# Four of the eight block quads of the second output projection by seven products instead of eight, with its row sums on VectorE and part of its row multiplications on GpSimd

**Profile.** The page is one execution under the profiler, slowest core; times in us unless marked ns, Lnnn a source line. Parts: engine busy times, 40 slices in busy tenths (PEclk is TensorE's granted clock), DMA queues, the critical chain, the costliest instruction groups (busy, mean ns, idle before and its releaser), DMA issues.

```text
span 1146.2 us, 20188 instructions; the slowest of 8 cores (1137.3 to 1146.2 us)
## 1 busy us (share of the span) xinstructions
PE 1094.3 (95%) x5790; PEld 525.2 (46%) x5790; DVE 733.0 (64%) x1155; ACT 506.2 (44%) x1116; POOL 351.7 (31%) x400
## 2 busy tenths in 40 slices
PE   3889999999999999899999999999999999999997
PEld 1434544444444555444444444555544444444443
DVE  4548884445444578596676765877887455556854
ACT  4648531222235866644554425999810014342000
POOL 0003221111112323321111203666534454432543
PEclk9998999999999999999999999999999999999999
DMA  8899767877869676579999989764436789442542
GB/s 257 194 236 229 154 169 137 169 136 137 154 129 221 166 154 147 106 135 218 194 190 206 174 175 239 155 141 88 131 130 198 212 200 224 76 130 100 177 155 92
DMA packets 74074, 190.19 MB, mean 166 GB/s; under 512 B 8944, under 2 KB 16112, under 8 KB 71152
## 3 DMA queue, kind: packets, MB, share of 16 engines
q0 software_dynamic: 27648, 67.12, 37.5%
q1 hardware_dynamic: 45888, 121.69, 34.6%
q10 hardware_dynamic: 432, 0.10, 0.0%
HBM read 225.54 MB, written 30.44 MB: 223 GB/s over the span
## 4 chain that ended last, share of the span: by engine, by line
PE 83%; DMA 6%; DVE 4%; issue 3%; ACT 2%; SPq 1%; POOL 0%; DVEq 0%; ACTq 0%; POOLq 0%
PE mm L954 33%; PE mm L1013 14%; PE sc L1013 9%; PE mm L1063 5%; PE sc L1063 5%; PE tr L1013 4%; DMA KV<-x 4%; PE av L1013 4%; PE tr L1063 3%; PE av L1063 2%; DMA G<-wf 1%; PE av L1116 1%; PE sc L1088 1%; PE tr L1103 1%; DMA a<-R 1%
## 5 line engine op out<-in xcount | busy, mean ns | idle before, releaser
L954 PE MATMUL mm<-R,W 128*128 128x512 bf16 x2048 | 455.9, 380 | 0.4 <-ACT R L1634 0.4
L954 PEld LDWEIGHTS mm<-R,W 128*128 128x128 f16 x2048 | 197.2, 98 | 225.8 <-issue 2.4
L1013 PE MATMUL mm<-R,W 128*128 128x512 bf16 x544 | 122.1, 379 | 3.0 <-DVE E L1298 2.0
L1733 ACT ACTIVATE G<-sc,nmax 128x128 f16<-128x128 f32 x256 | 90.7, 367 | 50.7 <-DVE nmax L1378 50.7
L1853 POOL TENSOR_TENSOR G<-G,rsum 128x512 f16<-128x512 f16 x64 | 68.4, 1069 | 140.0 <-DVE rsum L1387 138.4
L1885 POOL TENSOR_TENSOR KV<-KV,G 128x512 f32<-128x512 f32 x51 | 67.0, 1313 | 98.0 <-DVE G L1490 70.5
L1013 PE MATMUL sc<-R,W 128*128 128x512 bf16 x408 | 92.0, 379 | 0.0
L1013 PEld LDWEIGHTS mm<-R,W 128*128 128x128 f16 x544 | 52.9, 98 | 66.5 <-issue 3.7
L1836 POOL DMA_DIRECT2D W<-wv x54 | 28.5, 528 | 155.3 <-PE mm L1013 57.5
L1063 PE MATMUL mm<-R,W 128*128 128x512 bf16 x320 | 72.3, 379 | 0.0
L1063 PE MATMUL sc<-R,W 128*128 128x512 bf16 x288 | 66.1, 379 | 2.4 <-DVE R L1448 2.4
(11 more groups left out here) (191 smaller groups left out, 1614.1 us busy)
## 6 DMA issues: line engine op xcount, KB each, us to landing
W<-wq POOLq DMA_DIRECT2D x32, 512.0 KB, 7.9
W<-wo POOLq DMA_DIRECT2D x32, 512.0 KB, 7.2
G<-wf SPq DMA_DIRECT2D x29, 512.0 KB, 7.4
KV<-x SPq DMA_DIRECT2D x14, 1024.0 KB, 17.9
W<-wfq SPq DMA_DIRECT2D x28, 512.0 KB, 4.1
W<-wv POOLq DMA_DIRECT2D x54, 256.0 KB, 7.2
W<-wk POOLq DMA_DIRECT2D x52, 256.0 KB, 7.2
KV<-xr SPq DMA_DIRECT2D x52, 256.0 KB, 4.8
```

The lines of the kernel that those rows point to most:

```text
L954: m = e.matmul(mm[mm_bank(n)][:], wt, mov, start=(c == 0), stop=(c == KC - 1))
L1013: last_ = e.matmul(bank, factor(h, r, kind)[:, c * 128:(c + 1) * 128], mov, start=(c == 0 and m in (1, 2, 5)), stop=(c == 7), skip_group_c ...
L1733: m = e.activation(Abuf[b % 3][:, j * 128:(j + 1) * 128], sc[b % 2][:, j * 128:(j + 1) * 128], AF.Exp, bias=nmax[:, n % 4, j:j + 1], accum ...
```

**Old kernel.**

- median of 3 runs: 1147.74 us (1146.0 to 1178.28)
- the profiled execution, its own time: 1147.79 us
- its span, slowest of 8 cores: 1146.2 us (1137.3 to 1146.2)
- granted TensorE clock of the cores: 0.993 to 0.998
- TensorE busy: 1094.3 us (95%)
- VectorE busy: 733.0 us (64%)
- ScalarE busy: 506.2 us (44%)
- GpSimd busy: 351.7 us (31%)
- plain projections' matmuls (line 954): 2048 of 5790, 512 of them in the second output projection
- chain that ended last: TensorE 83%, DMA 6%, VectorE 4%, issue 3%

**Reference program.**

```python
x = L0_attn_x                                  # (2, 8192, 2048) float32
xn = layernorm(x)
q, k, v = xn @ wq.T, xn @ wk.T, xn @ wv.T      # 16 heads of 128, rope on q and k
w = softmax(einsum('bshd,bstd->bsht', q, k) / sqrt(128))   # heads against heads, in each token
attn = einsum('bsht,bstd->bshd', w, v) @ wo.T
# ternary feed-forward layer
w_scale = mean(abs(weight))
w_quant = clip(round(weight / w_scale), -1, 1)
a_scale = max(abs(xn), axis=-1)
x_quant = clip(round(xn * (127 / a_scale)), -127, 127)
ffn = einsum('bsi,oi->bso', x_quant, w_quant) * (w_scale * (a_scale / 127))
return x + attn + ffn
```

**Modification.** The last four of the eight block quads of half 1's output projection become a stage of their own (SP), between the 16 plain groups that are left and the feed-forward stage: 28 products of 8 matmuls in place of 16 groups of 16. For these, VectorE makes 20 sums of weights (128x1024 in float16, five in each quad) and 20 sums of token blocks (128x1024, sixteen beside the plain groups and four in the feed-forward stage of half 0). ScalarE copies one product of each quad to SBUF, VectorE adds the others, and GpSimd adds the part that two tiles share to both. The 32 tiles of the feed-forward input are no longer made one to a group: 20 go beside the 16 plain groups and 12 beside the first products of the new stage. GpSimd does the row multiplication of 14 of them after its own addition; VectorE keeps 18. The loads of residual tiles are ordered by use, all ahead of the feed-forward weight loads in SyncE's queue.

```diff
@@ -29,12 +29,12 @@
...
 MASKED = -1.0e30
 INV_SQRT_HD = float(1.0 / np.sqrt(np.float32(128.0)))
-SQ, SK, SV, SF, SO = range(5)
+SQ, SK, SV, SF, SO, SP = range(6)
 STAGES = [(0, SQ), (0, SK), (0, SV), (1, SQ), (1, SK), (1, SV),
-          (0, SO), (0, SF), (1, SO), (1, SF)]
+          (0, SO), (0, SF), (1, SO), (1, SP), (1, SF)]
 ATT_STAGE = {(1, SQ): 0, (0, SO): 1}
@@ -84,6 +84,13 @@
 NQ = NOB // 2
 NPP = 7 * NQ
+NST = 4
+NPL = 8 - NST
+NPT = 4 * NPL
+OBS1 = [r + 8 * i for r in range(NPL) for i in range(2)]
+O_ORDER = (2, 5, 1, 3, 4, 6, 7)
 def products(r):
@@ -101,6 +108,10 @@
...
     elif _st in (SK, SV):
         GROUPS += [(_h, _st, q, 0) for q in range(NPP)]
+    elif _st == SP:
+        GROUPS += [(_h, SP, q, 0) for q in range(7 * NST)]
+    elif (_h, _st) == (1, SO):
+        GROUPS += [(_h, SO, ob, t) for ob in OBS1 for t in range(2)]
     elif (_h, _st) in ATT_STAGE:
         GROUPS += [(_h, _st, ob, t) for t in range(2) for ob in range(4)]
@@ -121,6 +132,11 @@
 def at(h, r, m):
     return INDEX[h, SK if r < NQ else SV, 7 * (r % NQ) + products(r).index(m), 0]
+def o_at(i, m):
+    return INDEX[1, SP, 7 * i + O_ORDER.index(m), 0]
 def quad_of(n):
@@ -167,8 +183,17 @@
...
                 _held[_s][_p] = (_h, _r, _kind)
                 _free[_s][_p] = at(_h, _r, {"w22": 4, "w21": 6, "w11": 3, "w12": 7}[_kind])
+    elif _st == SP:
+        for _i in range(2 * NST):
+            _s = min(range(NW), key=lambda k: max(_free[k]))
+            UNITS.append((_h, _st, _i))
+            PLACE.append((_s, 0))
+            FREED.append(max(_free[_s]))
+            READ_BY.append(_held[_s])
+            _held[_s] = [None, None]
+            _free[_s] = [o_at(_i // 2, 7)] * 2
     else:
-        for _i in range(NPROD // 4 if _st == SF else NOB):
+        for _i in range(NPROD // 4) if _st == SF else OBS1 if (_h, _st) == (1, SO) else range(NOB):
             _s = min(range(NW), key=lambda k: max(_free[k]))
             UNITS.append((_h, _st, _i))
@@ -181,6 +206,8 @@
 def unit(h, st, ob):
+    if (h, st) == (1, SO):
+        return BASE[h, st] + OBS1.index(ob)
     return BASE[h, st] + (ob // 4 if st == SF else ob)
@@ -206,7 +233,7 @@
...
     else:
         ON_ACT.append(_st == SQ and _n % 2 == 0)
-    if _st in (SF, SK, SV):
+    if _st in (SF, SK, SV) or _st == SP and O_ORDER[_ob % 7] in (2, 5, 1):
         EVICTED.append(None)
     elif ON_ACT[-1]:
@@ -268,6 +295,34 @@
 TILE_AT = [[2 * ob + t for gh, gs, ob, t in GROUPS if (gh, gs) == (h, SO)] for h in range(2)]
+TILE_AT[1] += [s for r in range(NPL, 8) for s in (2 * r + 1, 2 * r + 16, 2 * r + 17, 2 * r)]
+AHEAD_O = {}
+for _i in range(NST):
+    _g = o_at(_i, 2)
+    for _kind, _back in (("s2", 3), ("s5", 2), ("s1", 1), ("s6", 0), ("s7", -1)):
+        AHEAD_O.setdefault(_g - _back, []).append((_kind, _i))
+NAHEAD = NPT * 5 // 4
+CENTRE_AT = {}
+for _s in range(32):
+    _n = first(1, SO) + (_s * 4 // 5 if _s < NAHEAD else NPT + (_s - NAHEAD) * (7 * NST - 6) // (32 - NAHEAD))
+    CENTRE_AT.setdefault(_n, []).append(_s)
+SCALE_AT = {_n + 1: _l for _n, _l in CENTRE_AT.items()}
+CLIP_AT = {_n + 2: _l for _n, _l in CENTRE_AT.items()}
+ON_POOL = [s for s in range(32) if (s % 2 == 1 if s < NAHEAD else (s - NAHEAD) % 3 == 1)]
+O_TOKENS = [(m, k) for m in (3, 4, 6, 7) for k in range(4)]
+O_TOKENS_AT = {}
+for _i, _mk in enumerate(O_TOKENS):
+    O_TOKENS_AT.setdefault(first(1, SO) + _i * NPT // 17, []).append(_mk)
+for _k in range(4):
+    O_TOKENS_AT[first(0, SF) + 30 + 4 * _k] = [(1, _k)]
 SCORES_AT = {at(h, 2 * NQ - 1, (3, 6)[b]): (h, b) for h in range(2) for b in range(2)}
 ROW_MAX_AT = {at(h, 2 * NQ - 1, (4, 7)[b]): (h, b) for h in range(2) for b in range(2)}
@@ -435,6 +490,8 @@
...
     v_wq = sem("v_wq")
     v_ev = sem("v_ev")
+    g_dq = sem("g_dq")
+    g_fo = sem("g_fo")
     a_c2 = sem("a_c2")
     v_e = sem("v_e")
@@ -535,6 +592,63 @@
         at = k * 4096 + c * 512
         return XS[h][:, at:at + 512]
+    OBANKS = [(sc[0][:], sc[1][:]), (tr[:].bitcast(F32), av[:]), (mm[0][:], mm[1][:])]
+    O_SPARE = [KVf[:, 6656 + 512 * i:7168 + 512 * i] for i in range(3)]
+    O_SPARE += [VH[:, 6656 + 512 * i:7168 + 512 * i] for i in range(3)]
+    s1_o = [S[:, 512 * i:512 * (i + 1)].bitcast(WEIGHTS) for i in range(2)]
+    NKV = 4 * NQ
+    def o_pair(i):
+        return (i - NST) % 3
+    def o_evicted(i, m):
+        return EVICTED[o_at(i, m)]
+    def o_last(p):
+        return max(i for i in range(NST) if o_pair(i) == p)
+    def attended(i, t, c, count=1):
+        of = QA[1][:].rearrange("p (b h u) -> p b h u", h=H, u=32)[
+            :, t * 16:(t + 1) * 16, 8 * i + c:8 * i + c + count, :]
+        return of if count > 1 else of[:, :, 0, :]
+    def o_sum(m, k):
+        if m == 1:
+            return O_SPARE[k].bitcast(TOKENS)
+        at_ = (6, 7, 3, 4).index(m) * 4096 + k * 1024
+        return R[2][:, at_:at_ + 1024]
+    def o_weights(i, kind):
+        u = BASE[1, SP] + 2 * i + (kind[1:] in ("11", "12", "7"))
+        part = 1024 if kind in ("w22", "w12", "s7") else 0
+        return W16[PLACE[u][0]][:, part:part + 1024]
+    def o_raw_in(i, kind):
+        u = BASE[1, SP] + 2 * i + (kind in ("w11", "w12"))
+        return d_w[PLACE[u][0]][0], 16 * LOADS[u]
+    def o_factor(i, kind):
+        if kind in ("s2", "s5"):
+            return O_SPARE[4 + (kind == "s5")].bitcast(WEIGHTS)
+        if kind == "s1":
+            return s1_o[i % 2]
+        return o_weights(i, kind)
+    def o_scaled(h, s):
+        if h == 0:
+            return v_dq, s + 1
+        done = sum(k in ON_POOL for k in range(s + 1))
+        return (g_dq, done) if s in ON_POOL else (v_dq, 33 + s - done)
     KBANKS = [(mm[0][:], mm[1][:]), (tr[:].bitcast(F32), av[:]), (sc[0][:], sc[1][:])]
     KF_BANKS = [mm[2][:], mm[3][:]]
@@ -756,7 +870,7 @@
             e.dma_start(out=W8[PLACE[u][0]], in_=wfq_d[ob]).then_inc(d_f[PLACE[u][0]], 16)
         def xr_load(h, s):
-            n = h * NBATCH + s
+            n = h * NBATCH + (s if h == 0 else TILE_AT[1].index(s))
             if h == 1:
                 e.wait_ge(d_out[s % 4], 16 * stored[0, s])
@@ -772,9 +886,9 @@
...
                 e.wait_ge(p_av, NBATCH + TILE_AT[0].index(s) - 5)
             if n >= 4:
-                e.wait_ge(d_xr[s % 4], 16 * (n // 4))
+                e.wait_ge(d_xr[n % 4], 16 * (n // 4))
             e.dma_start(out=y_tile(s), in_=xr_in[s // 2, 2 * h + s % 2]
-                        ).then_inc(d_xr[s % 4], 16)
+                        ).then_inc(d_xr[n % 4], 16)
         def out_store(h, s):
             if (h, s) == (1, Y_ORDER[-1]):
@@ -863,9 +977,15 @@
...
                     xr_load(0, TILE_AT[0][s])
                 elif h == 1 and s >= 12:
-                    xr_load(1, s)
-                if s >= 24 and s % 2 == 0:
+                    xr_load(1, TILE_AT[1][s])
+                if h == 0 and s >= 24 and s % 2 == 0:
                     f_load(h, (s - 24) // 2)
+            if h == 1:
+                for i in range(3):
+                    f_load(h, i)
+                e.wait_ge(p_mm, o_at(NST - 1, 1) + 1)
+                load_row(S, YSCALE, 1, d_S)
+                f_load(h, 3)
             f_load(h, 4)
             if h == 0:
@@ -879,16 +999,12 @@
                 if h == 0 and b >= 3 and m == 6:
                     for s in range(XR_AT[b], XR_AT[b + 1]):
-                        xr_load(1, s)
+                        xr_load(1, TILE_AT[1][s])
                 if h == 0 and (b, m) == (2, 7):
                     e.wait_ge(v_y[2], 3)
                     e.wait_ge(v_y[3], 3)
                     load_row(BA, NEGMEAN, 1, d_BA)
-            if h == 0:
-                for k in range(4):
-                    e.wait_ge(v_y[k], 8)
-                load_row(S, YSCALE, 1, d_S)
         for i in range(4):
             e.wait_ge(d_out[i], 16 * 16)
@@ -1015,6 +1131,51 @@
                                  skip_group_check=True)
             last_.then_inc(p_mm, 1)
+        def o_product(q):
+            i, m = q // 7, O_ORDER[q % 7]
+            of = NKV + i
+            A, B = OBANKS[o_pair(i)]
+            bank = {1: KF_BANKS[i % 2], 2: A, 4: A, 7: A, 5: B, 3: B, 6: B}[m]
+            kind = {1: "s1", 2: "s2", 3: "w11", 4: "w22", 5: "s5", 6: "s6", 7: "s7"}[m]
+            if kind in ("w11", "w22"):
+                e.wait_ge(*o_raw_in(i, kind))
+            else:
+                e.wait_ge(v_s[kind], of + 1)
+            if m in (2, 5):
+                if i >= 3:
+                    e.wait_ge(v_ev, o_evicted(i - 3, 7 if m == 2 else 6))
+                elif o_pair(i) == 2:
+                    e.wait_ge(v_ev, EVICTED[bank_group(1, SO, 0 if m == 2 else 1)])
+                else:
+                    for key in v_y:
+                        e.wait_ge(key, 8)
+            elif m == 1:
+                if i >= 2:
+                    e.wait_ge(v_kf, of - 1)
+                else:
+                    e.wait_ge(v_ev, EVICTED[bank_group(1, SO, 2 + i)])
+            elif m == 3:
+                e.wait_ge(a_k5, of + 1)
```

(155 more changed lines are left out.)

**Outcome.** The edit cost 1.5% of the run time.

The change made the kernel slower. Its median is 1163.8 us against 1146.9 us for the kernel before, timed on the same chips; the ratio of the two is 1.015, with a 95% interval of 1.0125 to 1.0174. Forecast were 1142.5 us, with a range of 1139 to 1149.

What follows compares the result with a forecast made beforehand. The prediction took TensorE to bound the kernel through the second output projection: 1147.7 - 6.9 (matmuls removed) + 2 (new waits) = 1142.8 us, rounded down to 1142.5 for earlier residual tiles; range 1139 to 1149 us in 8 of 10 cases.

Steps and rivals of the forecast that it cites:

- the 32 matmuls that go: Second output projection: 32 of 512 TensorE matmuls go, 0.216 us each, a gain of 6.9 us, 0.6% of the span.
- the feed-forward stage would start without a new wait: Feed-forward stage behind the new products: should start with no new wait, as its tiles are clipped earlier.
- 2 us of new waits: New stage: 0.5 us of new TensorE waits in each quad, 2 us in all, near nothing in the plain groups.
- the signs: VectorE multiplication took 1.14 us beside a busy GpSimd; GpSimd gets busier in the new stage, 31 us of 48.
- 40 to 50 us in the products: VectorE's estimated time in the new stage of 48.4 us, against 13.6 in 25 us before.
- The other side: New stage: VectorE over 55 us, TensorE waits 9 us or more, ends near 1150 us; slower by over 2%: 0.02.
- relief for VectorE: Plain groups: ten multiplications leave VectorE and 16 token sums come, so near no new TensorE waits there.

**Why the prediction was wrong.**

**The main cause.** The stretch meant here runs from the first plain group of the second output projection to the feed-forward stage behind it. The change put 36 sums with two SBUF inputs on VectorE and 22 more passes on GpSimd (instructions of 512 columns, 1.27 us each alone) into it, beside 32 passes that were there. A VectorE instruction with two SBUF inputs, or one of the short clips of the feed-forward input, that comes upon a running pass stands still until the pass ends. In the changed kernel 16 of the 32 clips took 1.13 to 1.68 us, where before all took 0.28 to 0.30 us. VectorE, whose work adds up to 74 us at undisturbed durations, was busy 107.6 us, and TensorE waited for it. With GpSimd's passes cut to 64 of 512 columns, and every instruction of VectorE left as it was, VectorE was busy 72.5 us, the stretch took 103.6 us instead of 125.9, which is what TensorE's matmuls need, and the kernel 1140.7 us instead of 1163.8.

**What held.** The prediction let TensorE bound the stretch before (110.5 us), and put the 32 matmuls that go at 6.9 us. Both were so: 32 matmuls at 0.216 us are 6.9 us, and that gain is real: with the short GpSimd passes it was measured in full, 110.5 - 103.6 = 6.9 us. That the feed-forward stage would start without a new wait held too: it follows the last product with no gap, and the time from there to the end is 104.3 us against 104.4.

**The step that failed: 2 us of new waits.** The prediction put 0.5 us of waits on each quad of seven products and near nothing on the plain groups. Measured on the slowest core were 18.7 us in the 28 products (67.05 us for 48.4 us of matmuls) and 3.7 us in the 16 plain groups (58.97 for 55.3). 22.4 - 6.9 = 15.5 us is the loss of the stretch, and nearly all of the difference of 16.9 us between the medians.

**Where that number came from.** The prediction saw the signs: a multiplication at 1.14 us beside a busy GpSimd, and a busier GpSimd to come. But it put the weight sums at their 0.69 us, from stages in which GpSimd was busy 20 to 25% of the time, and gave VectorE 40 to 50 us in the products. Its list adds up to 43 us with the 1.14 us charged to the multiplications alone, so at most 7 us were left for the rest. The price falls on every instruction with two SBUF inputs that meets a pass, whatever its own length: cut to 128 columns, a token sum still took 0.86 us. And it falls on the clips, which went from 0.288 to 0.826 us on the mean. They were not priced beyond their own time, and 32 times 0.54 us is 17 us, the largest of four items that grew by 40 us together over the stretch (token sums 9, multiplications 9, weight sums 6). In the products themselves the prediction counted 12 clips, and 17 ran there.

**The other side was named, but undersized.** The prediction's way to a slower kernel, VectorE and GpSimd slowing each other, is what happened. It asked for over 55 us of VectorE in the products and priced that at 9 us. VectorE was busy only 54.25 us there, and TensorE lost 18.7: in the seven products TensorE and VectorE wait for each other in turn, so VectorE is idle at some times (12.8 of 67.05 us) and late at others. Busy time under the length of the stretch did not mean that there was room.

**Moving the multiplications did not free VectorE.** The prediction counted as relief for VectorE that the multiplications leave it. With all 14 of them back on VectorE the stretch became 2 to 3 us shorter, all of it in the plain groups. An instruction of 0.68 us on VectorE had been traded for a pass of 1.27 us that holds VectorE.

**What it was not.** With the additions from PSUM put first in VectorE's order only 2 us came back, so the order was a small part (the granted clock was lower in that run, so it may be worth somewhat more). With GpSimd's passes short, but each behind two fills with zeros, which only write, so that GpSimd needed nearly its old time for a tile, TensorE lost 3.2 us; so the length of the chain GpSimd, VectorE, ScalarE, VectorE is worth at most about that. With 28 of the 36 sums cut to an eighth, 13.8 us came back and 8.5 stayed: VectorE's own new work makes the loss larger, but does not make it alone, as the run of 103.6 us with all sums whole shows. With only the 22 added GpSimd passes short, the stretch took 112.0 us: 14 us of the loss come with the added passes, 8.4 with the old ones.

**What to carry to other kernels.**

Before giving work to GpSimd to relieve VectorE, look at what VectorE runs at the same time: additions from PSUM went on at 0.68 us beside it, but sums with both inputs in SBUF and clips of 0.28 us stood until the pass ended, so that moving 0.68 us of work off VectorE made a pass of 1.27 us that could hold it. Price a short VectorE instruction by the pass it may meet, not by its own duration, and take durations only from rows of a stretch where the other engine is as busy as it will be. Busy time alone does not tell what TensorE loses: with VectorE busy 72 us it lost nothing in a stretch of 104 us, and 3 us in one of 107 us, where GpSimd took longer for each tile. At 91 to 96 us busy in 112 it lost 8, and at 108 in 126 it lost 22.

**What the runs showed of the hardware.**

A fill on GpSimd, which reads nothing, did not hold a two-input sum at all (0.68 us, where 1.73 us were seen beside a pass that reads), but it held a clip. Rows of the run with short passes and fills, two on VectorE and one of two fills on GpSimd:

```profile
1019.60 0.67 DVE L1713 TENSOR_TENSOR W<-W 128x1024 f16<-128x1024 f16 x1
1019.76 0.87 POOL L2092 MEMSET G<- 128x336 f32 x2
1020.20 0.58 DVE L1596 TENSOR_SCALAR R<-R 128x512 bf16<-128x512 bf16 x1
```

The sum ran beside the fills in 0.67 us. The clip took 0.58 us, where one alone takes 0.28 to 0.30, and ended at 1020.78, 0.15 us after the second fill (1020.63). In the changed kernel a clip that met a pass that reads ended 0.15 us after it too (949.57 against 949.42 us). A fill is short (0.38 us), so the mean of all clips rose little: 0.375 us, against 0.32 with the short passes alone. By the Trainium skill ("SBUF — State Buffer", "Who interferes with whom") `tensor_scalar`, the clip's operation, can run in a 2-port performance mode, and an instruction in such a mode contends with GpSimd. The rows agree.

The granted clock fell in the stretch on five of the eight cores of the changed kernel. Windows of core 3 (length; busy time and instructions of TensorE, its weight loads, VectorE, ScalarE and GpSimd; granted clock; DMA share and GB/s):

```profile
987.00:1000.00 13.00, 8.01 (x35) 3.07 (x33) 12.44 (x16) 5.64 (x10) 10.01 (x9) 1.00 0.47 79
1000.00:1010.00 10.00, 5.66 (x24) 2.32 (x24) 8.29 (x10) 3.23 (x5) 7.99 (x7) 1.00 0.02 3
1010.00:1020.00 10.00, 8.01 (x30) 3.39 (x31) 8.20 (x12) 3.49 (x5) 4.33 (x5) 0.83 0.27 45
```

TensorE had been busy 13.7 of 23 us when a part of the next window ran at the lower level of 1.2 GHz; the eight matmuls at 1011.99 took 3.51 us where others took 1.89, which is 1.6 us. How much of that reaches the time is less clear: the three cores whose clock stayed at 1.00 through the stretch took 124.8, 124.8 and 125.5 us, this one 126.0. Core 7, one of the three, had been busy 11.4 of 20 us (980 to 1000 us) and kept its clock. Before, all cores took 110.5 to 110.7 us, at a clock of 1.00.
